# A hybrid attention and state-space layer on eight cores: image 1 loaded by another queue, landmark pooling on TensorE, the skip term on GpSimd, the last scan in halves, and new engine sequences

### What is the reference?

```python
x = x + attention(layernorm(x))       # 16 heads of 8; landmarks = means of 4 rows of q and k (64 of them)
x = x + spectral_ffn(layernorm(x))    # fft, complex 128x128 product, inverse fft, bias
x = x + mamba(layernorm(x))
x = x + spectral_ffn(layernorm(x))

# attention: y = L @ (P @ (N @ v)), then y @ W_proj
L = softmax(q @ k_l.T); N = softmax(q_l @ k.T)
P = iterative_inv(softmax(q_l @ k_l.T))
for _ in range(6):                    # inside iterative_inv, 64x64 per head
    KV = K @ V
    V = 0.25 * V @ (13 * I - KV @ (15 * I - KV @ (7 * I - KV)))

# mamba: 256 channels, 16 states
x_, res = split(x @ W_in); u = silu(causal_conv4(x_) + conv_b)
delta, Bm, Cm = split(u @ W_x); delta = softplus(delta @ W_dt + b_dt)
state = exp(delta * A) * state + delta * Bm * u      # along the 256 rows
y = (state . Cm + u * D) * silu(res);  return y @ W_out
```

### Which lines change?

- Start: the load of image 1 is issued by ScalarE's queue; the identity, with a new 128 x 32 pooling matrix beside it, by SyncE's. Sums of four rows for the landmarks, which VectorE reduced out of PSUM from a second pair of transposes, are now a product of the normalised rows with the pooling matrix, copied out by ScalarE.
- The skip term: GpSimd forms `u * D` (128 x 512, once for each image), and TensorE adds it by transposes into the first unit's sum; the products of `u` with a diagonal matrix go.
- The tail: the last unit's scan, product with C (image 1), sum, gating and output projection go by halves of the channels (`last`, `hc`, `y`, `gated`, `out`); the halves of the sum have a PSUM bank each.
- New sequences on all five engines. Among other moves, image 0 goes further ahead in the rounds of the inverse, `f/0` follows `proj/0` at once, `delta/1` stands ahead of `bc/1`, `b.7/0` and `b.7/1` move back, and `g/0` stands behind `out/1`.
- Idle products: 1 more ahead of `conv/1`, 5 ahead of the first pick of B (`b.0/0`).

```diff
 IDLE = {"x": (10, 0), "xn": (1, 0), "pool": (1, 0), "K": (0, 0), "N": (0, 0), "Y0": (0, 0), "square": (0,) * 2 * NITER,
-        "cube": (0,) * 2 * NITER, "proj": (0, 0), "norm": (0, 3), "conv": (0, 0),
-        "delta": (0, 0), "b": (0, 0)}
+        "cube": (0,) * 2 * NITER, "proj": (0, 0), "norm": (0, 3), "conv": (0, 1),
+        "delta": (0, 0), "b": (5, 0), "duT": (0, 0)}
...
     "PE": """
-        xn/0 xn/1 landmarks/0 K/0 v/0 landmarks/1 N.0/0 v/1 N.1/0 K/1 N.0/1 NT.0/0 N.1/1 NT.1/0 sums/0 NT.0/1
-        N_values/0 NT.1/1 w/0 sums/1 N_values/1 Y0/0 w/1 turn_weights/0 square.0/0 L.0/0 cube.0/0 Y0/1
-        fold_back/0 square.1/0 square.0/1 fold_projections/0 cube.1/0 cube.0/1 L.0/1 square.1/1 square.2/0
-        cube.1/1 cube.2/0 LT.0/0 square.2/1 square.3/0 L.1/0 cube.2/1 cube.3/0 LT.0/1 square.4/0 square.3/1
-        L.1/1 cube.3/1 cube.4/0 LT.1/0 square.4/1 square.5/0 L_sums/0 cube.5/0 cube.4/1 L_values/0 LT.1/1 proj/0
-        square.5/1 f/0 cube.5/1 L_sums/1 L_values/1 norm/0 fold_late/0 conv/0 proj/1 res/0 x2T/0 f/1 delta/0
-        bc/0 norm/1 conv/1 x2T/1 b.0/0 res/1 duT/0 b.7/0 bc/1 delta/1 drive.1/0 duT/1 sum.0/0 b.0/1 drive.2/0
-        b.7/1 sum.1/0 drive.1/1 drive.3/0 sum.0/1 drive.2/1 drive.4/0 sum.2/0 drive.3/1 sum.1/1 drive.5/0
-        drive.4/1 sum.3/0 drive.6/0 sum.2/1 drive.5/1 sum.4/0 sum.5/0 sum.3/1 sum.4/1 drive.6/1 sum.6/0 skip/0
-        sum.5/1 turn_y/0 sum.7/0 skip/1 sum.6/1 out/0 turn_y/1 sum.7/1 g/0 out/1 g/1
+        xn/0 landmarks/0 v/0 xn/1 K/0 N.0/0 landmarks/1 N.1/0 v/1 K/1 N.0/1 NT.0/0 N.1/1 NT.1/0 sums/0 NT.0/1
+        N_values/0 NT.1/1 w/0 sums/1 N_values/1 Y0/0 turn_weights/0 square.0/0 w/1 L.0/0 cube.0/0 Y0/1
+        fold_back/0 square.1/0 fold_projections/0 square.0/1 cube.1/0 L.0/1 cube.0/1 square.2/0 LT.0/0 cube.2/0
+        square.1/1 L.1/0 square.3/0 cube.1/1 LT.0/1 cube.3/0 square.2/1 L.1/1 square.4/0 cube.2/1 cube.4/0
+        LT.1/0 square.3/1 square.5/0 cube.3/1 L_sums/0 cube.5/0 square.4/1 L_values/0 cube.4/1 proj/0 f/0 LT.1/1
+        square.5/1 L_sums/1 cube.5/1 norm/0 x2T/0 fold_late/0 conv/0 L_values/1 proj/1 res/0 f/1 delta/0 bc/0
+        norm/1 x2T/1 conv/1 res/1 b.0/0 duT/0 delta/1 bc/1 drive.1/0 sum.0/0 b.0/1 duT/1 b.7/0 drive.2/0 sum.1/0
+        drive.1/1 drive.3/0 sum.0/1 drive.2/1 drive.4/0 sum.1/1 drive.3/1 sum.2/0 drive.5/0 drive.4/1 sum.3/0
+        drive.6/0 sum.2/1 sum.4/0 drive.5/1 sum.5/0 b.7/1 sum.3/1 sum.4/1 drive.6/1 sum.6/0 sum.5/1 turn_y/0
+        y.0/0 y.1/0 out/0 sum.6/1 out.1/0 turn_y/1 y.0/1 y.1/1 out/1 out.1/1 g/0 g/1
     """,
...
     "ACT": """
-        rstd0/0 rstd0/1 xn/0 landmarks/0 q/0 xn/1 v/0 landmarks/1 K_exp/0 v/1 q/1 N.0/0 N.1/0 NT.0/0 K_exp/1
-        N.0/1 NT.1/0 N.1/1 NT.0/1 w/0 NT.1/1 w/1 Yc.0/0 Sx.0/0 turn_weights/0 fold_back/0 Yc.1/0 Sx.1/0 Sx.0/1
-        Yc.0/1 fold_projections/0 L_sub.0/0 Yc.1/1 Sx.1/1 Sx.2/0 Yc.2/0 LT.0/0 Sx.2/1 Yc.3/0 Sx.3/0 Yc.2/1
-        L_sub.0/1 LT.0/1 Sx.4/0 Yc.3/1 Sx.3/1 L_sub.1/0 Yc.4/0 LT.1/0 Sx.4/1 Sx.5/0 Yc.5/0 Yc.4/1 L_sums/0
-        L_sub.1/1 Yc.5/1 proj/0 Sx.5/1 LT.1/1 stats/0 L_sums/1 norm/0 fold_late/0 conv/0 v_gate/0 res/0 proj/1
-        res_gate/0 x2T/0 delta/0 stats/1 soft/0 bc/0 norm/1 diag.3/0 decay.0/0 x2T/1 conv/1 v_gate/1 res/1
-        decay.1/0 res_gate/1 bc/1 delta/1 duT/0 soft/1 diag.4/0 diag.1/1 decay.0/1 duT/1 decay.2/0 decay.1/1
-        diag.2/1 decay.3/0 decay.2/1 decay.4/0 diag.3/1 diag.5/0 diag.4/1 decay.3/1 diag.6/0 decay.5/0 decay.4/1
-        diag.5/1 decay.6/0 decay.5/1 decay.7/0 diag.6/1 decay.6/1 decay.7/1 yT/0 yT/1 out/0 out/1
+        rstd0/0 pool/0 xn/0 rstd0/1 landmarks/0 v/0 pool/1 q/0 xn/1 K_exp/0 landmarks/1 q/1 N.0/0 v/1 N.1/0
+        K_exp/1 NT.0/0 N.0/1 NT.1/0 N.1/1 NT.0/1 w/0 NT.1/1 w/1 Sx.0/0 Yc.0/0 turn_weights/0 fold_back/0 Yc.0/1
+        Yc.1/0 fold_projections/0 Sx.1/0 Sx.0/1 Yc.2/0 L_sub.0/0 Sx.2/0 LT.0/0 Sx.1/1 Yc.1/1 L_sub.0/1 Yc.3/0
+        Sx.3/0 LT.0/1 Yc.2/1 Yc.4/0 Sx.2/1 Sx.4/0 L_sub.1/0 Yc.3/1 LT.1/0 Sx.3/1 Sx.5/0 Yc.5/0 L_sums/0 Yc.4/1
+        Sx.4/1 L_sub.1/1 proj/0 Yc.5/1 LT.1/1 stats/0 Sx.5/1 L_sums/1 norm/0 x2T/0 fold_late/0 conv/0 v_gate/0
+        res/0 proj/1 res_gate/0 delta/0 stats/1 soft/0 bc/0 norm/1 decay.0/0 diag.3/0 conv/1 res/1 v_gate/1
+        x2T/1 res_gate/1 decay.1/0 duT/0 delta/1 bc/1 soft/1 diag.1/1 diag.2/1 decay.0/1 decay.2/0 diag.4/0
+        duT/1 decay.1/1 decay.2/1 decay.3/0 diag.3/1 decay.4/0 decay.5/0 diag.5/0 decay.3/1 diag.4/1 decay.4/1
+        decay.6/0 diag.6/0 diag.5/1 decay.5/1 decay.7/0 decay.6/1 diag.6/1 decay.7/1 yT/0 yT/1 out/0 out/1
     """,
...
     "POOL": """
-        K_sum/0 landmarks/0 mamba_weights/0 K_sum/1 pickers/0 G.0/0 landmarks/1 G.1/0 G.0/1 G.1/1 G.2/0 G.3/0
-        G.2/1 G.3/1 G.4/0 G.5/0 G.4/1 G.5/1 ffn1/0 diag.1/0 ffn1/1 diag.2/0 scan.0/0 scan.1/0 scan.0/1 scan.2/0
-        scan.1/1 scan.3/0 scan.2/1 scan.4/0 scan.3/1 scan.5/0 scan.4/1 scan.6/0 scan.5/1 scan.7/0 scan.6/1
+        landmarks/0 pickers/0 K_sum/0 mamba_weights/0 landmarks/1 K_sum/1 G.0/0 G.1/0 G.0/1 G.2/0 G.1/1 G.3/0
+        G.2/1 G.4/0 G.3/1 G.5/0 G.4/1 G.5/1 ffn1/0 skip/0 diag.1/0 ffn1/1 diag.2/0 scan.0/0 skip/1 scan.1/0
+        scan.0/1 scan.2/0 scan.1/1 scan.3/0 scan.2/1 scan.4/0 scan.3/1 scan.5/0 scan.4/1 scan.6/0 scan.5/1
+        scan.7/0 scan.6/1
     """,
...
     "DVE": """
-        x/0 x/1 xn/0 xn/1 pool/0 landmarks/0 pool/1 K/0 landmarks/1 K_sum/0 N.0/0 N.1/0 K/1 N.0/1 NT.0/0 N.1/1
-        NT.1/0 K_sum/1 sums/0 NT.0/1 NT.1/1 w/0 Y0/0 w/1 sums/1 S.0/0 L.0/0 cube.0/0 Y0/1 S.1/0 S.0/1 L_sub.0/0
-        cube.0/1 cube.1/0 S.1/1 S.2/0 L.0/1 cube.1/1 cube.2/0 L_sub.0/1 S.2/1 S.3/0 L.1/0 cube.3/0 cube.2/1
-        L_sub.1/0 S.3/1 S.4/0 L.1/1 cube.3/1 cube.4/0 L_sub.1/1 S.5/0 S.4/1 cube.5/0 L_sums/0 L_values/0
-        cube.4/1 proj/0 S.5/1 ffn1/0 stats/0 cube.5/1 norm/0 L_sums/1 conv/0 L_values/1 cut_v/0 proj/1 u/0
-        cut_res/0 ffn1/1 stats/1 sres/0 delta/0 norm/1 soft/0 conv/1 bc/0 cut_v/1 drive.0/0 u/1 cut_res/1
-        scan.0/0 sres/1 delta/1 bc/1 soft/1 scan.1/0 drive.0/1 scan.0/1 scan.2/0 scan.1/1 scan.3/0 scan.2/1
-        scan.4/0 scan.3/1 scan.5/0 scan.4/1 scan.6/0 drive.7/0 scan.5/1 scan.7/0 scan.6/1 drive.7/1 scan.7/1
-        gated/0 hc.7/1 out/0 gated/1 ffn2/0 out/1 ffn2/1
+        x/0 xn/0 x/1 xn/1 landmarks/0 K/0 N.0/0 landmarks/1 K_sum/0 N.1/0 K/1 N.0/1 NT.0/0 N.1/1 NT.1/0 K_sum/1
+        sums/0 NT.0/1 NT.1/1 w/0 Y0/0 sums/1 S.0/0 w/1 L.0/0 cube.0/0 Y0/1 S.1/0 L_sub.0/0 S.0/1 cube.1/0 L.0/1
+        cube.0/1 S.2/0 L_sub.0/1 cube.2/0 S.1/1 L.1/0 S.3/0 cube.1/1 L_sub.1/0 cube.3/0 S.2/1 S.4/0 L.1/1
+        cube.2/1 cube.4/0 S.3/1 S.5/0 L_sub.1/1 cube.3/1 cube.5/0 S.4/1 L_sums/0 L_values/0 cube.4/1 proj/0
+        ffn1/0 stats/0 S.5/1 norm/0 cube.5/1 L_sums/1 conv/0 L_values/1 cut_v/0 proj/1 u/0 cut_res/0 ffn1/1
+        stats/1 sres/0 delta/0 norm/1 soft/0 conv/1 cut_v/1 bc/0 cut_res/1 u/1 drive.0/0 sres/1 scan.0/0 delta/1
+        bc/1 soft/1 scan.1/0 drive.0/1 scan.0/1 scan.2/0 scan.1/1 scan.3/0 scan.2/1 scan.4/0 scan.3/1 scan.5/0
+        scan.4/1 scan.6/0 drive.7/0 scan.5/1 last.0/0 last.1/0 scan.6/1 drive.7/1 gated.0/0 last.0/1 gated.1/0
+        hc.0/1 last.1/1 hc.1/1 gated.0/1 gated.1/1 out/0 out/1 ffn2/0 ffn2/1
     """,
 }
...
-TAB, TABW = table_layout(("ident", P), ("qmask", HH), ("kmask", HH),
+TAB, TABW = table_layout(("ident", P), ("pool", NL // TT), ("qmask", HH), ("kmask", HH),
                          ("part1", 1), ("part2", 1), ("pick", NS), ("halfsum", P))
+FIRST = P + NL // TT
...
+    put("pool", p[:, None] // POOLED == np.arange(NL // TT)[None, :])
...
         def _(sp):
-            for b in range(B):
-                sp.dma_start(xin[:, b], x[b].rearrange("(t p) c -> p t c", p=P)).then_inc(x_in[b], 16)
+            sp.dma_start(xin[:, 0], x[0].rearrange("(t p) c -> p t c", p=P)).then_inc(x_in[0], 16)
+            sp.dma_start(tb[:, 0:FIRST], tab[:, 0:FIRST]).then_inc(I["ident_in"], 16)
             sp.dma_start(wqkv[:, :], W_attn).then_inc(I["qkv_in"], 16)
-            sp.dma_start(tb[:, P:], tab[:, P:]).then_inc(I["tab_in"], 16)
+            sp.dma_start(tb[:, FIRST:], tab[:, FIRST:]).then_inc(I["tab_in"], 16)
...
-                for k in range(2):
-                    for t in range(TT):
-                        mm = pe.transpose(bank(b, k)[:, t * P:(t + 1) * P], a_xn[b][:, t, :], ident)
+                for t in range(TT):
+                    mm = pe.matmul(bank(b, 1)[:, t * (NL // TT):(t + 1) * (NL // TT)], a_xn[b][:, t, :], const("pool"),
+                                   start=True, stop=True)
                 mm.then_inc(S["a_xT_ps"], 1)
+                turn(bank(b, 0), a_xn[b], S["a_xT_ps"])
...
             def turn_du(b, _):
+                keep_busy(bank(b, 2), IDLE["duT"][b])
...
+                def add_turned(a, first, last):
+                    for d in range(DT):
+                        for t in range(TT):
+                            mm = pe.matmul(bank(b, 0)[:, t * DI + d * P:t * DI + (d + 1) * P],
```

(186 more changed lines are left out.)

### Where does the old version spend its time?

One profiled execution on the slowest core, in us unless ns is written; L12 is line 12 of the kernel. 1 busy time (PEld: TensorE's weight loads), 2 busy tenths in 40 slices (PEclk: granted clock), 3 DMA queues, 4 the chain that ended last, 5 costly groups with the idle time before them and its releaser, 6 DMA issues.

```text
span 143.9 us, 4114 instructions; the slowest of 8 cores (142.9 to 143.9 us)
## 1 busy us (share of the span) xinstructions
PE 130.4 (91%) x1681; PEld 104.3 (72%) x1681; DVE 117.2 (81%) x213; ACT 92.2 (64%) x233; POOL 60.8 (42%) x59
## 2 busy tenths in 40 slices
PE   6689999999999999999889858578999999999991
PEld 2277877869697978795677636456788899999990
DVE  0757998467889897689778999599999999999873
ACT  3244898143647474644379979799999999940301
POOL 8000566114651541300000600606999989997000
PEclk9999999999999999999999999999999999999999
DMA  4798720000000000000000070077625323200011
GB/s 91 115 228 121 107 75 0 5 0 7 5 5 0 5 5 5 5 0 5 0 0 0 12 209 11 5 67 224 145 43 178 68 82 46 100 5 0 0 33 40
DMA packets 8050, 7.37 MB, mean 51 GB/s; under 512 B 2496, under 2 KB 5728, under 8 KB 8032
## 3 DMA queue, kind: packets, MB, share of 16 engines
q1 hardware_dynamic: 7888, 7.05, 22.7%
q10 hardware_dynamic: 144, 0.07, 0.2%
HBM read 6.82 MB, written 0.29 MB: 49 GB/s over the span
## 4 chain that ended last, share of the span: by engine, by line
PE 71%; DVE 18%; ACT 3%; issue 3%; DMA 3%; DVEq 0%; SPq 0%
PE PS L724 11%; PE PS L758 7%; PE PS L544 6%; PE PS L547 4%; DVE arena L1453 3%; PE PS L554 3%; PE PS L595 3%; PE PS L483 3%; PE PS L601 3%; PE PS L493 3%; PE PS L679 3%; DMA xin<-in_L_attn_a_x 3%; PE PS L754 2%; DVE conv L1378 2%; PE PS L415 2%
## 5 line engine op out<-in xcount | busy, mean ns | idle before, releaser
L1176 POOL TENSOR_TENSOR arena<-arena,c_ring 128x1024 f32<-128x1024 f32 x15 | 35.1, 2363 | 15.0 <-DVE arena L1453 14.1
L1453 DVE TENSOR_TENSOR_SCAN arena<-arena,PS 128x1024 f32<-128x1024 f32 x16 | 35.9, 2277 | 0.7 <-PE PS L724 0.6
L1050 ACT ACTIVATE arena<-delta_all,negA 128x255 f32<-128x255 f32 x64 | 26.5, 498 | 0.2 <-DVE arena L1453 0.2
L1149 POOL TENSOR_TENSOR work<-work 128x432 f32<-128x432 f32 (+1 forms) x12 | 11.5, 969 | 26.5 <-DVE work L1286 26.5
L544 PE MATMUL PS<-work 64*64 64x72 f32 x576 | 21.6, 225 | 0.0
L544 PEld LDWEIGHTS PS<-work 64*64 64x64 f32 x576 | 19.3, 133 | 0.1
L724 PE MATMUL PS<-arena 128*128 128x256 f32 x80 | 19.0, 384 | 0.2 <-DVE arena L1453 0.2
L867 ACT ACTIVATE arena<-PS 128x512 f32<-128x512 f32 (+1 forms) x12 | 8.9, 746 | 13.1 <-PE PS L758 6.3
L724 PEld LDWEIGHTS PS<-arena 128*128 128x128 f32 x80 | 14.4, 190 | 3.0 <-issue 1.3
L758 PE MATMUL PS<-tb,arena 128*128 128x128 f32 x112 | 14.1, 273 | 0.2 <-POOL arena L1176 0.2
L758 PEld LDWEIGHTS PS<-tb,arena 128*128 128x128 f32 x112 | 12.8, 141 | 1.3 <-POOL arena L1176 0.4
(11 more groups left out here) (195 smaller groups left out, 275.2 us busy)
## 6 DMA issues: line engine op xcount, KB each, us to landing
c_ring<-c_dram SPq DMA_DIRECT2D x16, 256.0 KB, 4.5
df<-in_dft SPq DMA_DIRECT2D x1, 384.0 KB, 3.5
xin<-in_L_attn_a_x SPq DMA_DIRECT2D x2, 128.0 KB, 3.4
win<-in_L_attn_b_W_in SPq DMA_DIRECT2D x1, 256.0 KB, 6.2
convw_b<-in_L_attn_b_conv_w SPq DMA_DIRECT2D x1, 256.0 KB, 6.1
xT<-in_xT SPq DMA_DIRECT2D x2, 128.0 KB, 2.4
out_x<-m_xn SPq DMA_DIRECT2D x2, 128.0 KB, 1.8
wqkv<-in_L_attn_a_W_attn SPq DMA_DIRECT2D x1, 192.0 KB, 4.2
```

The lines of the kernel that those rows point to most:

```text
L1050: ins = act.activation(dA[b][:, k % 2, d, n, 1:T], delta[b][:, d, 1:T], ACT.Exp, scale=negA[:, d, NQ * k + n:NQ * k + n + 1])
L1149: pool.tensor_tensor(Gz[b][:, 0:LINE, c0:ZC], Gz[b][:, 0:LINE, c0:ZC], Sz[b][:, 0:LINE, c0:ZC], ALU.subtract).then_inc(E["G_ready"][b], 1)
L1176: pool.tensor_tensor(hc[b][:, k % 2].rearrange("p d n t -> p d (n t)"), hst[b][:, k % 2].rearrange("p d n t -> p d (n t)"), c_ring[b][:, k ...
L1453: dve.tensor_tensor_scan(flat(hst[b][:, k % 2]), flat(dA[b][:, k % 2]), flat(driven(b)), 0.0, ALU.mult, ALU.add).then_inc(E["h_ready"][b], 1)
```

### What were the times without the change?

| what | value |
|---|---|
| measured time, median of 3 | 146.28 us (145.42 to 146.92) |
| span of the profiled execution, slowest core | 143.9 us |
| spans of the 8 cores in it | 142.9 to 143.9 us |
| TensorE busy | 130.4 us (91%) |
| VectorE busy | 117.2 us (81%) |
| ScalarE busy | 92.2 us (64%) |
| GpSimd busy | 60.8 us (42%) |
| the chain that ended last | TensorE 71%, VectorE 18%, ScalarE 3%, DMA 3% |

### Did it help?

The kernel now needs 5.6% more time.

The changed kernel takes 154.60 us (median of 5, 153.13 to 158.47) against 146.28 us for the kernel before. The ratio is 1.056, with a 95% interval of 1.051 to 1.062: slower by 5.6%, where 143.2 us was predicted.

What follows compares the result with a forecast made beforehand. TensorE was taken as the limit to about 62 us, VectorE from the scan at 95.21 us, both alternating at the end; 1.3 + 1.1 + 0.7 = 3.1 us, from 146.28 to 143.2 us, 8 times in 10 between 141.2 and 146.2 us.

Steps and rivals of the forecast that it cites:

- the landmark products can begin 1.3 us earlier, and the dense stage keeps that: Start: image 0 alone in front and pooling as a product let TensorE's landmark products begin earlier; 1.3 us gained in all.
- delta's products ahead of B's and C's save up to 1.9 us, of which I count 1.1: Middle, image 1's way to the scans: products for B and C no longer precede delta's; up to 1.9 us, 1.1 counted.
- the skip term falls in a pause of GpSimd and costs near nothing: Skip term, before GpSimd's second unit: takes 0.4 us off TensorE for each image, near nothing for the end.
- the rounds of the inverse, where image 0 runs ahead, are the strongest way to lose: Inverse rounds: TensorE waits 0.5 us in each of ten or so, giving 148.3 us; slower by over 1% given 0.10.
- the tail in halves gives 0.7 us: Tail: 1.34 us of FFN products leave the chain and halves overlap, but VectorE's own work stays; 0.7 us gained.
- the idle products cost nothing: Idle products stand where TensorE waits anyway, so they were priced at no cost.

### Why was the prediction wrong?

**The main cause: GpSimd's steps at the start hold VectorE, and TensorE's clock falls behind the hold.** The step that failed is a term that the sum of the prediction lacks: it priced GpSimd's new sequence at nothing, but for the skip term, and it had none for TensorE's clock. The change moved the masked landmark keys (1.04 us) and the widening of the pickers (1.89 us) to the front of GpSimd's sequence. There they run beside VectorE's normalisation of image 1, which took 3.02 us instead of 0.60 in seven of eight cores; TensorE was busy 2.18 of 4 us, and its clock then stood at half for 3.4 us in four cores, 6.8 us in two and 13.7 us in the slowest. The hold was the same in these seven cores, so what the clock adds is seen among them: image 1's attention rows came at 74.8 to 75.2 us in the four, at 76.5 and 76.8 us in the two and at 79.8 us in the slowest, and at 71.6 us in the core that was spared. With only that stretch of GpSimd's sequence put back the kernel took 148.5 us, not 154.6: 6.1 of the 8.3 us lost, or 1.4% above the kernel before and not 5.6%. Moved forward alone in the kernel before, the pickers made it 151.8 us instead of 147.0, and there the three cores whose cast began late enough to hold nothing stayed at 142.9 to 143.0 us while the five others took 146.7 to 150.0 us.

The Trainium skill, "SBUF — State Buffer", section "Who interferes with whom", states that VectorE and GpSimd share one pair of ports to SBUF, that a VectorE instruction in a two-port mode (`tensor_scalar`, the form of the normalisation, can run in one) contends for it with GpSimd, and that whoever issues first holds it for the whole instruction while the other "fully blocks". The traces agree on the hold: in core 0 VectorE's two instructions, 0.60 us together alone, ended 0.08 us behind GpSimd's keys and 0.08 us behind its cast. On who comes first they agree only roughly: an instruction of VectorE recorded 0.13 or 0.18 us ahead of GpSimd's got through, and one recorded 0.06 to 0.07 us ahead, as in the seven cores, was held. The Trainium skill, "TensorE: Matmul & The Clock Gate", section "What's actually happening", states that a gate sets TensorE's clock by how busy the engine has been; the traces agree, with 1.00 in the core that was busy 3.96 of 4 us and 0.50 in the core that was busy 2.18.

**Step "the landmark products can begin 1.3 us earlier, and the dense stage keeps that": the first half right, the second wrong.** They began 1.1 us earlier in the median core with the start alone, but its last K product ended 0.1 us earlier, and the kernel was the same (0.999, 0.995 to 1.004). Image 1's pooling and turning, 0.78 us of TensorE's time (9.46 to 10.24 us in core 3 of that run), had lain ahead of image 0's landmark products, where TensorE waited, and now lay in the dense stage. The prediction priced what ended earlier and not what had filled the wait.

**Step "delta's products ahead of B's and C's save up to 1.9 us, of which I count 1.1": lost on VectorE.** The products did turn round, but VectorE still had to split B and C ahead of softplus, and that split now fell on GpSimd's first product with C and on the skip term: 1.80 and 1.14 us, where it had been 0.28 and 0.48. With GpSimd's start put back, image 1 needed 16.4 us from its second normalisation to softplus, against 15.7 before. With the split also moved behind softplus it needed 14.1 us, so 1.6 us were there to be saved, but the scan waits for the split too and came 15.62 us behind that normalisation, against 15.65 before. The kernel then took 147.5 us instead of 148.5; the fall of the clock near 100 us was left in one core, not in six.

**Step "the skip term falls in a pause of GpSimd and costs near nothing": wrong.** GpSimd was free, but VectorE was not: image 0's skip term stretched an instruction over two elements a partition from 0.16 to 1.01 us.

**Step "the rounds of the inverse, where image 0 runs ahead, are the strongest way to lose": there, but small.** The waits that it named, 0.5 us in each of ten or so rounds, did not come. With the changed rounds, and with GpSimd's start put back and the split behind softplus, TensorE was busy for 33.24 of the 34 us from 28 to 62 us, and with the old rounds for 33.80: 0.6 us in all. Image 1's attention rows came 0.7 us later with them (71.91 against 71.24). One more hold of VectorE lies in these rounds: an instruction of 128x256 on image 0's way to its attention rows (`errL<-errL,rsumL`) took 1.16 us beside GpSimd in every core with the changed rounds, and 0.42 us in every core with the old ones. How much of the 0.7 us is its doing was not tried. With the rounds and the middle in their old sequence, and the start, the scans and the tail changed, the kernel was still slower by 0.6% (0.1 to 1.2%).

**Step "the tail in halves gives 0.7 us": right in kind, but not kept.** From its last driving product to its last instruction VectorE took 12.09 us in the median core before and 11.63 us after: 0.5 us. The scans ahead of it, in their new sequence, took as much more, so from the second scan to the end of VectorE's work the kernel with GpSimd's start put back and the split behind softplus needs 46.63 us, as before.

**Step "the idle products cost nothing"** was not tried by itself.

The shares can be read from the time at which VectorE's last instruction ends in the median core, 5.9 us later than before: 3.4 us go with the two early steps (146.88 against 143.50 us) and 1.2 us with the split of B and C (143.50 against 142.34). Of the other 1.4 us (142.34 against 140.98), 1.1 us are lost by image 1's attention rows (71.91 against 70.86), though its last product of K ends no later than before, and 0.3 us between there and the second scan. The first is the rounds' sequence for at least 0.4 us, since the rows vary by 0.3 us between two runs with the same rounds; the second was not told apart further. The slowest core lost 9.3 us, because its low clock lasted longest.

### What carries over to other kernels?

When a step of GpSimd is moved, ask which instructions of VectorE it will run beside, which of them have all their operands in SBUF, and which lie on the path: two microseconds of "free" GpSimd work can stand in front of an instruction over two elements a partition. A wait that follows is paid a second time if it lets TensorE's clock fall, and with eight cores the metric takes the longest of eight such falls. An earlier start is worth only what is not pushed behind it: list what used to run in the wait that is closed.

### What did the runs show of the hardware?

- The smallest instructions are held like the large ones: one of 128x2 went from 0.16 to 1.01 us, two of 128x4 together from 0.24 to 1.76 us, a cast of 48x256 from 0.28 to 1.80 us.
- What was held had all its tensors in SBUF. VectorE's instructions that read PSUM kept their time beside GpSimd's to within 0.05 us in all seven traces: the scan of 128x1024 took 2.28 us alone and 2.29 us beside GpSimd, the driving product of 128x1024 1.23 us either way. The statistics of 128x128, out of SBUF, kept theirs too (0.28 and 0.29 us).
- A few tenths of a microsecond decide. The cores of one execution fell into both outcomes: of eight cores with the pickers first, three lost nothing and ended at 142.9 to 143.0 us.
- The cost of one fall of the clock varied fourfold between cores of one execution, 3.4, 6.8 and 13.7 us at half clock behind the same wait (TensorE busy 2.18 or 2.19 of the 4 us before it).
